# A two-layer graph kernel: the place of the diagonal read, the count of unread matmuls, and gather limits in registers

## The diff under test

Three things are changed. VectorE reads the next tile's diagonal in one of four places of its iteration, chosen by the part that holds the diagonal (parts 0 to 3 for tiles 0 to 15, 16 to 31, 32 to 47 and 48 to 63); before, it was always the last place, which is now that of part 3. One unread matmul follows each part (three before) and each pair (four before); 40 are new in the iteration of the last tile, 5 in each of the three iterations behind the stream, and 20 ahead of the pairs. GpSimd puts the three limits of the gathers into registers once, and each gather names the register in place of the number.

```diff
-    IDLE1 = 3
-    IDLE2 = 2
...
+            value_limit = pool.to_reg((P - 1) * GROUP * N + 2 * N - 1)
+            row_limit = pool.to_reg(N - 1)
+            half_limit = pool.to_reg(HW - 1)
...
-                        bounds_check=(P - 1) * GROUP * N + 2 * N - 1, oob_is_err=False).then_inc(vals_landed[v], 16)
+                        bounds_check=value_limit, oob_is_err=False).then_inc(vals_landed[v], 16)
...
-                        bounds_check=N - 1, oob_is_err=False).then_inc(gathered[v], 16)
+                        bounds_check=row_limit, oob_is_err=False).then_inc(gathered[v], 16)
...
-                    bounds_check=rows - 1, oob_is_err=False).then_inc(landed, 16)
+                    bounds_check=limit, oob_is_err=False).then_inc(landed, 16)
...
                 last.then_inc(folded, 1)
-                unread_products(IDLE1)
+                unread_products(1)
...
                 for k in jobs_of(n - 2):
                     first_sums(k)
+                if n == TILES - 1:
+
+                    unread_products(40)
+                if n >= TILES + 1:
+                    unread_products(5)
                 if n + 1 < TILES:
                     fold(n + 1, 2)
                     fold(n + 1, 3)
...
                 last.then_inc(sums2_ready, 1)
-                unread_products(2 * IDLE2)
+                unread_products(1)
...
             pe.wait_ge(own_ready, TILES)
             pe.wait_ge(first_added, JOBS)
             pe.wait_ge(var_ready, TILES)
+            unread_products(20)
             for g in range(PAIRS):
                 sums_of(g)
...
+            def diagonal_in(n, q):
+
+                if n + 1 < TILES and diag_part(n + 1) == q:
+                    diagonal(n + 1)
+
             for n in range(TILES + 4):
+                diagonal_in(n, 0)
                 if n < TILES:
                     largest_keys(n)
                     lower_bits(n)
                     entries(n)
                 for k in jobs_of(n - 3):
                     first_add(k)
+                diagonal_in(n, 1)
                 if 3 <= n < TILES + 3:
                     moments(n - 3)
...
                 if n < TILES:
                     indices(n)
+                diagonal_in(n, 2)
                 if n >= 4:
                     z_copy(n - 4)
                     own_part(n - 4)
                 if 3 <= n < TILES + 3:
                     scaled(n - 3)
-                if n + 1 < TILES:
-                    diagonal(n + 1)
+                diagonal_in(n, 3)
```

More of the change, by code:

```diff
@@ L417, in row_gathers, with z_gather @@
                         in_offset=bass.IndirectOffsetOnAxis(ap=col[:, g, b:b + 1], axis=0),
-                        bounds_check=N - 1, oob_is_err=False).then_inc(gathered[v], 16)
-            def z_gather(to, g, b, rows, landed):
+                        bounds_check=row_limit, oob_is_err=False).then_inc(gathered[v], 16)
+            def z_gather(to, g, b, rows, limit, landed):
                 gp.indirect_dma_start(
@@ L434, in _ @@
                     need(pool, first_summed, k - ZRING + 1)
-                    z_gather(z_first[:, k % ZRING, :], k // 2, k % 2 * 2, HW, first_gathered[k % ZRING])
+                    z_gather(z_first[:, k % ZRING, :], k // 2, k % 2 * 2, HW, half_limit, first_gathered[k % ZRING])
             pool.wait_ge(folded, TILES * PARTS)
@@ L440, in _ @@
                 t = JOBS + k
-                z_gather(z_late[:, k, :], t // 2, t % 2 * 2, HW, late_gathered[k])
+                z_gather(z_late[:, k, :], t // 2, t % 2 * 2, HW, half_limit, late_gathered[k])
             pool.wait_ge(z_landed[0], 16 * (TILES // QUAD // 2))
@@ L448, in _ @@
                     need(pool, sums2_ready, g - SRING + 1)
-                    z_gather(z_shared[:, s, :], g, SHARED, N, shared_gathered[s])
+                    z_gather(z_shared[:, s, :], g, SHARED, N, row_limit, shared_gathered[s])
                 need(pool, sums2_ready, (t - RING2) // 2 + 1)
-                z_gather(z_full[:, w, :], g, t % 2 * 2 + 1, N, full_gathered[w])
+                z_gather(z_full[:, w, :], g, t % 2 * 2 + 1, N, row_limit, full_gathered[w])
         @block.tensor
```

## What the kernel has to compute

```python
# layer 0: x1 = layernorm(x + 0.9 * (adj @ x) + 0.1 * h)
# layer 1, feats = x1:
pos, neg = (adj > 0), (adj < 0)
node = concat([pos @ feats, neg @ feats]) @ node_weight + node_bias
edge = (adj @ feats) @ edge_weight + edge_bias
out  = layernorm(x1 + relu(node) + edge)
```

## Where the time went without the edit

| | before |
|---|---|
| time, median of 3 | 985.2 us |
| profiled execution, its own time | 981.73 us |
| its span | 980.0 us |
| PE busy | 820.2 us (84%) |
| DVE, ACT, POOL busy | 570.3, 625.0, 487.4 us |
| signs, L675, 256 of 1905 ns | 487.1 us |
| fold products, L478, 2048 | 279.4 us |
| unread products, L461, 792 recorded | 229.4 us |
| gathers, L405, L415, L421 | 159.4, 159.6, 161.0 us |
| DMA, `adj` loads | 256 of 1 MB |

### Profiler output for the unedited kernel

One profiled execution on the slowest core, in us unless ns is written; L12 is line 12 of the kernel. 1 busy time (PEld: TensorE's weight loads), 2 busy tenths in 40 slices (PEclk: granted clock), 3 DMA queues, 4 the chain that ended last, 5 costly groups with the idle time before them and its releaser, 6 DMA issues.

```text
span 980.0 us, 19317 instructions
## 1 busy us (share of the span) xinstructions
PE 820.2 (84%) x6491; PEld 558.4 (57%) x6595; DVE 570.3 (58%) x2950; ACT 625.0 (64%) x738; POOL 487.4 (50%) x510
## 2 busy tenths in 40 slices
PE   2887988798888988898887879889888884899997
PEld 1655655465656656665555556656556652466664
DVE  1345555656656655666555665656655675376765
ACT  4786777677777877777776666777666740234452
POOL 2344444444434444444545554555545567677772
PEclk9999999999989999999999998999999995599999
DMA  8899999999999999999999899989999913234332
GB/s 339 358 393 385 370 389 362 410 381 411 403 404 401 388 397 407 409 407 409 406 406 391 326 405 361 359 326 405 363 349 356 353 54 99 58 95 113 106 101 59
DMA packets 68805, 316.33 MB, mean 323 GB/s; under 512 B 16536, under 2 KB 25452, under 8 KB 35936
## 3 DMA queue, kind: packets, MB, share of 16 engines
q1 hardware_dynamic: 48624, 281.89, 73.2%
q0 software_dynamic: 17920, 25.31, 8.8%
q10 hardware_dynamic: 2160, 7.87, 2.0%
HBM read 308.69 MB, written 12.58 MB: 328 GB/s over the span
## 4 chain that ended last, share of the span: by engine, by line
DMA 36%; PE 35%; issue 8%; ACT 7%; POOL 6%; DVE 6%; SPq 1%; POOLq 0%; ACTq 0%; DVEq 0%
DMA big<-in_adj 25%; DMA z_first<-z_rows,col 8%; PE bank L461 7%; ACT big L675 7%; PE bank L478 6%; PE bank L580 4%; PE bank L588 4%; PE bank L518 3%; POOL gathered L415 3%; PE bank L521 2%; PE bank L505 2%; PE bank L578 2%; POOL vals L405 1%; DMA bias<-in_L_gnn_edge_bias 1%; PE bank L499 1%
## 5 line engine op out<-in xcount | busy, mean ns | idle before, releaser
L675 ACT ACTIVATE big<-big 128x2048 bf16<-128x2048 f32 x256 | 487.1, 1905 | 119.9 <-DMA big<-in_adj 115.0
L478 PE MATMUL bank<-big,bit_of 128*128 128x256 bf16 x2048 | 279.4, 282 | 92.1 <-ACT big L675 92.1
L405 POOL DMA_INDIRECT vals<-in_adj,at x160 | 159.4, 996 | 369.3 <-DVE at L879 313.0
L478 PEld LDWEIGHTS bank<-big,bit_of 128*128 128x128 bf16 x2048 | 199.4, 101 | 160.9 <-ACT big L675 117.9
L461 PE MATMUL bank<-bit_of,ident_b 128*128 128x512 bf16 x792 | 229.4, 390 | 6.0 <-issue 0.7
L415 POOL DMA_INDIRECT gathered<-in_x,col x160 | 159.6, 998 | 49.9 <-issue 49.9
L421 POOL DMA_INDIRECT big<-z_rows,col x110 | 110.9, 1009 | 38.8 <-issue 31.0
L461 PEld LDWEIGHTS bank<-bit_of,ident_b 128*128 128x128 bf16 x896 | 90.0, 100 | 52.4 <-issue 4.7
L819 DVE MAX8 keys<-bank 128x8 f32<-128x256 f32 x128 | 48.9, 423 | 67.5 <-PE bank L478 67.4
L886 DVE TENSOR_SCALAR pick<-row_no,rec,vals 128x128 f32<-128x128 f32 x160 | 44.0, 350 | 69.4 <-DMA vals<-in_adj,at 69.4
L895 DVE SCALAR_TENSOR_TENSOR r<-bank,xg 128x128 f32<-128x128 f32 x64 | 18.4, 287 | 108.2 <-PE bank L521 108.2
(11 more groups left out here) (135 smaller groups left out, 1164.3 us busy)
## 6 DMA issues: line engine op xcount, KB each, us to landing
big<-in_adj SPq DMA_DIRECT2D x256, 1024.0 KB
z_rows<-zq ACTq DMA_DIRECT2D x15, 512.0 KB, 9.2
xg<-in_x SPq DMA_DIRECT2D x8, 512.0 KB, 9.7
hg<-in_L_gnn_h SPq DMA_DIRECT2D x8, 512.0 KB, 11.3
out<-partial SPq DMA_DIRECT2D x16, 256.0 KB, 2.6
vals<-in_adj,at POOLq DMA_INDIRECT x160
gathered<-in_x,col POOLq DMA_INDIRECT x160
big<-z_rows,col POOLq DMA_INDIRECT x110, 2.8
```

What stands on the lines that cost most here:

```text
L405: gp.indirect_dma_start(out=vals[:, g, b:b + 1], out_offset=None, in_=adj_values, in_offset=bass.IndirectOffsetOnAxis(ap=at[v][:, b:b + 1] ...
L478: last = nc.tensor.matmul(words[i][:, hf * WORDS:(hf + 1) * WORDS], bit_of[:, j, :], sg[n % SIGNS][:, k * WORDS:(k + 1) * WORDS], start=False,
L675: nc.scalar.activation(sg[n % SIGNS][:, :], A[n % QUARTERS], ACT.Sign, scale=LIFT).then_inc(signed, 1)
```

## On the chip

The kernel now needs 3.9% more time.

The kernel after takes 1023.34 us (median of four, 1020.73 to 1028.18) against 985.35 us before: a ratio of 1.0389, 95% interval 1.0341 to 1.0436. It is 38 us slower; 970 us had been forecast.

A forecast was written before the change was run, and what follows sets the result against it. The prediction took DMA to bound the stream until about 780 us, and gathers and TensorE together from about 831 us. Diagonal, pairs and registers gave 985.2 - 2 - 10 - 3 = 970 us, range 955 to 985.

The forecast's parts named there:

- TensorE would follow the gathers, 10 us less: In the pairs, from 831 us: three unread matmuls fewer per pair save 0.65 us each, so TensorE ends near 962, not 972.6.
- The forecast's strongest case against itself: In the stream: TensorE about 70% busy, clock drops to 1.2 GHz repeatedly, stream grows 20 us to 993; slower given 0.14.
- An earlier diagonal frees a queue that is already full, 2 us: In the stream: DMA share is 1.01 from 200 to 390 us, so reading the diagonal earlier gains only 2 us.
- The 20 unread matmuls ahead of the pairs have a share in the 10 us and let the gathers start without a stop: Ahead of the pairs, at clock 0.50 from 830 to 845 us: their gain is counted within the 10 us.
- Limits in registers, 3 to 5 us: In the gathers: registers shorten the 0.30 us issue by an estimated 0.03 to 0.05 us, 3 to 5 us over 96 gathers.

## Looking back

### Why the prediction was wrong

The main cause of the outcome is the step from four unread matmuls behind each pair to one. In the kernel before, with only that changed, the time went from 982.4 to 1035.4 us; in the kernel after, with only that put back, it fell from 1023.3 to 979.8 us. With one, TensorE was granted half its clock from 830 to 998 us, a pair took 5.88 us in place of 3.82, and GpSimd waited 2.28 us per pair for it. From the first pair to the end the kernel after took 194.3 us where the kernel before took 142.4; with only that number changed the two became 139.1 and 187.0.

- **TensorE would follow the gathers, 10 us less.** This is the step that failed. It took the 0.65 us of three unread matmuls per pair off TensorE at 2.4 GHz and kept the clock as it was. But the removed matmuls were part of what raised the clock. Without them a pair was 1.3 us less work at 1.2 GHz (three of 0.43 us), but all that remains stayed at 1.2 GHz, where a product of 128 x 256 takes 1.22 us and not 0.70. The forecast even stood on a row at clock 0.50 at the start of the pairs, and never asked what had lifted it by 860 us. It also read the distance of the pairs, 4.68 us, near the end alone: only the last seven pairs, which have one product more per tile, are so far apart, and at full clock the others were at 3.82 us, already no slower than three gathers (3.9 us). A time near the forecast was reachable: with the 20 unread matmuls moved behind the first wait, and one still behind each pair, three of four executions took 967 to 969 us; how much of that is due to the shorter pairs, no run shows. The fourth lost the clock at about 879 us, after TensorE had waited 0.48, 0.46 and 1.07 us for gathered rows, and took 1017 us. Being faster than the gathers is itself what opens such gaps.
- **The forecast's strongest case against itself.** With fewer unread matmuls behind the parts, the clock would drop in the stream, which would grow by 20 us, to 993 us in all. That named the clock, but in the wrong stage. In the stream the clock did fall, to between 0.85 and 0.90. TensorE's busy share in the two windows read was 82%, where it had been 87% and 85%, and not 70%, as the slower clock made the rest longer. Yet the first pair began 10.1 us earlier than before. With one unread matmul per part and four per pair the time was 979.8 us where it was 968.8 with three per part: 11 us, not 20, and no more than three kernels with one and the same stream differ by (its last sign pass ended at 780.4, 791.6 and 792.7 us). The clock stayed low for 168 us where TensorE was busy all the time, which an argument by busy share could not find. So a chance of 0.14 for slower was too low for a change that removes matmuls which nothing reads and which can only be there for the clock.
- **An earlier diagonal frees a queue that is already full, 2 us.** Wrong in size: the read of the diagonal moved alone took the kernel from 982.4 to 969.8 us, 12.7 us. The DMA share was 1.01 from 200 to 390 us, but from 20 to 200 us it was 0.97 at 382 GB/s, and 1.02 at 408 GB/s with the diagonal read early. The loads' waits for the diagonal fell from 153.4 to 22.5 us in 200 to 390 us. A share of busy time near 1 was taken for a full rate, and the forecast left out the stretch with most of the gain.
- **The 20 unread matmuls ahead of the pairs have a share in the 10 us and let the gathers start without a stop.** Nothing of it shows. They ran at 817.6 to 822.1 us, TensorE then waited 5.42 us for the first rows, the clock fell in that wait, and the pairs began at 0.50. With the unread matmuls behind parts and pairs as before and the diagonal read early, the kernel with the 20 (and the 55 others and the registers) took 968.8 us and the one without 969.8 us. Put behind the wait, they ran at 839.5 to 846.9 us and the clock rose during them, so that the pairs began at 1.00.
- **Limits in registers, 3 to 5 us.** Wrong: the idle time between two gathers is 0.30 us before and after. No row had shown that the limits cost anything, and no run shows this term.

By stage, in the profiled executions, the stream and what follows up to the first pair gave 10.1 us and the pairs took 51.9, together 41.8. By runs, the diagonal gives -13 us, the new unread matmuls and the registers -1, fewer behind the parts +11 and fewer behind the pairs +43. These are differences along one row of kernels from before to after, so that their sum of 41 must come out near the 38 measured and confirms none of them; only those of the diagonal and of the pairs are borne out by their traces.

The Trainium skill, "TensorE: Matmul & The Clock Gate", Part 1, says that sustained activity releases the throttle of TensorE's clock and idleness brings it back. On idleness this case agrees, as the clock fell within the wait of 5.42 us. If activity is read as the busy time of a profile, it does not agree: TensorE was busy for 8.00 of every 8 us from 830 to 998 us and stayed at 0.50.

### What to carry to other kernels

Unread matmuls are not idle work that can be trimmed by their own duration: before removing any, look in the granted clock for the stretch where it rises and ask which of them stand there, and test each place by itself. Work that is to raise a clock belongs behind the wait, not ahead of it: here the clock was lost in the wait of 5.4 us that followed. How few unread matmuls per pair would do is open: no run had two or three. A DMA share near 1 can hide some per cent of rate: compare the GB/s of stretches, and where a load waits for a reader, free its buffer in the place where its data land.

### What the runs showed of the hardware

- The granted clock depends on what it was before, and not only on the work. The same pairs, with one unread matmul each, ran at 1.00 in one stretch and at 0.50 for over 100 us behind it, and executions of one kernel took 967 to 969 us, with a mean clock of 0.876 to 0.889, or 1017 us, with 0.827.
- A profile's busy time doesn't tell whether the clock will rise. At 1.2 GHz a pair with one unread matmul filled TensorE (5.88 us, 0.43 of it unread), and the clock did not rise for 168 us. With four, in four kernels, it rose 8, 9, 16 and 23 us after the first pair began. Why is open: no run took the products and their weight loads apart.
- f32 unread matmuls of 128 x 128 raise the clock as bf16 ones do: 989.8 us with four of them, against 1035.4 with one bf16 matmul alone. So bf16 isn't needed.
- The clock also rose where no more unread matmuls came. The last seven pairs have one f32 product of 128 x 256 more per tile (L593 in the kernel after), which makes a pair 7.59 us long at 1.2 GHz. In all three executions that were at 0.50 until then, the clock rose after the first of these pairs: 24 us after it began in the kernel after, 8 us in the one with only the number per pair changed, and 17 us in the one with the 20 behind the wait. That it is this product that does it was not tested by itself. The rows are of the kernel after:

```profile
968.75 0.63 PE L463 MATMUL bank<-bit_of,ident_b 128*128 128x512 bf16 x1
...
974.63 0.63 PE L463 MATMUL bank<-bit_of,ident_b 128*128 128x512 bf16 x1
...
976.77 1.22 PE L593 MATMUL bank<-big 128*128 128x256 f32 x2
...
982.21 0.63 PE L463 MATMUL bank<-bit_of,ident_b 128*128 128x512 bf16 x1
...
999.46 0.70 PE L593 MATMUL bank<-big 128*128 128x256 f32 x2
```
